# Probabilities times values: both key tiles of four heads in one block

## The edit

The second key tile's block is issued right behind the first, at h = 5, 9 and 13 and, for the last quad, at h = 1 of the next slot. Before, the blocks stood at each odd h: the first key tile at 5, 9, 13 and 1, the second at 7, 11, 15 and 3. `probs_v` itself is unchanged, and so are all other stages, their places and the other engines' programs.

```diff
-                    if h in (1, 3) and last and real(k, last[1]):
-                        probs_v(k, *last, 3, h // 2)
-                    if h % 2 and h >= 5 and attend and real(k, attend[1]):
-                        probs_v(k, *attend, (h - 5) // 4, (h - 5) // 2 % 2)
+                    if h == 1 and last and real(k, last[1]):
+                        for q in range(QT):
+                            probs_v(k, *last, 3, q)
+                    if h % 4 == 1 and h >= 5 and attend and real(k, attend[1]):
+                        for q in range(QT):
+                            probs_v(k, *attend, (h - 5) // 4, q)
```

## What the kernel has to compute

```python
x = x + _layernorm(_L0_attn_ref(_layernorm(x), Wq, Wk, Wv))
x = x + _layernorm(_L0_ffn_ref(_layernorm(x), ...))

# _L0_attn_ref, 16 heads of 8
energy = jnp.einsum('bqhd,bkhd->bhqk', q, k)
attn = jax.nn.softmax(energy / jnp.sqrt(jnp.float32(D)), axis=-1)
out = jnp.einsum('bhqk,bkhd->bqhd', attn, v).reshape(B, S, D)

# inside _L0_ffn_ref, two attentions m
scores = jnp.einsum('mbhtk,mbhsk->mbhts', q, kk) / jnp.sqrt(jnp.float32(KD))
attn = jax.nn.softmax(scores, axis=-1)
ctx = jnp.einsum('mbhts,mbhsk->mbthk', attn, v)
```

## Where the time went without the edit

| what | value |
|---|---|
| time, median of 3 runs | 974.31 us (970.23 to 974.74) |
| span of the profiled execution | 965.8 us |
| TensorE matmuls (PE) busy | 858.2 us, 89% |
| VectorE (DVE) busy | 720.0 us, 75% |
| ScalarE (ACT) busy | 634.8 us, 66% |
| share of TensorE in the chain that ended last | 58% |
| PE busy between 400 and 500 us | 96.07 us, at granted clock 1.00 |

### Profiler output for the unedited kernel

How to read it: one execution, slowest core, us unless ns; L and a number is a source line. 1 busy time by engine, 2 the same in 40 slices (tenths; PEclk the granted TensorE clock), 3 DMA queues, 4 the chain that set the end, 5 groups by cost and what they waited for, 6 DMA issues and landing times.

```text
span 965.8 us, 25195 instructions
## 1 busy us (share of the span) xinstructions
PE 858.2 (89%) x7652; PEld 507.1 (53%) x7652; DVE 720.0 (75%) x1865; ACT 634.8 (66%) x1384; POOL 264.4 (27%) x412
## 2 busy tenths in 40 slices
PE   3686789999999999999999999999999997879995
PEld 2243355555555555555555555555555554534785
DVE  7684677878787877878787878787868685754666
ACT  2266367677777777777677777776776665646652
POOL 5203313232323242223232323223222123100233
PEclk9999699999999999999999999999999998989999
DMA  5415534434253433434334352524344222220011
GB/s 151 86 32 127 99 62 81 71 68 83 50 92 57 88 61 69 79 66 74 75 68 81 60 89 50 89 49 86 59 85 67 51 51 50 52 51 3 12 39 39
DMA packets 57878, 65.18 MB, mean 67 GB/s; under 512 B 7067, under 2 KB 51740, under 8 KB 53212
## 3 DMA queue, kind: packets, MB, share of 16 engines
q1 hardware_dynamic: 57826, 64.53, 35.2%
HBM read 42.69 MB, written 20.97 MB: 66 GB/s over the span
## 4 chain that ended last, share of the span: by engine, by line
PE 58%; DMA 20%; issue 6%; DVE 6%; ACT 4%; SPq 3%; POOL 2%; DVEq 1%; POOLq 0%; ACTq 0%
PE e_ps L730 17%; DMA qs<-shiftrow 16%; PE o_ps L748 15%; PE s_ps L720 13%; DMA ks<-part_scratch 3%; PE miscX L646 3%; SPq L393 2%; DVE rowmax L1061 2%; PE miscY L671 2%; PE miscX L711 2%; PE miscY L658 2%; ACT shiftrow L860 1%; ACT probs L847 1%; PE miscY L677 1%; PE miscX L702 1%
## 5 line engine op out<-in xcount | busy, mean ns | idle before, releaser
L1061 DVE TENSOR_REDUCE rowmax<-s_ps 128x2 f32<-128x512 f32 x768 | 515.8, 687 | 181.8 <-PE s_ps L720 175.0
L847 ACT ACTIVATE probs<-e_ps 128x512 f32<-128x512 f32 x768 | 445.4, 598 | 217.1 <-PE e_ps L730 212.0
L730 PE MATMUL e_ps<-qs,ks 128*128 128x256 bf16 x1536 | 299.9, 278 | 36.4 <-DMA qs<-shiftrow 31.8
L720 PE MATMUL s_ps<-ks,qs 126*128 126x256 bf16 x1536 | 301.5, 278 | 32.8 <-DMA ks<-part_scratch 25.2
L748 PE MATMUL o_ps<-probs,vext 128*32 128x256 f32 x3072 | 247.8, 395 | 0.1
L730 PEld LDWEIGHTS e_ps<-qs,ks 128*128 128x128 bf16 x1536 | 118.8, 99 | 180.5 <-ACT probs L847 85.1
L720 PEld LDWEIGHTS s_ps<-ks,qs 126*128 126x128 bf16 x1536 | 148.9, 100 | 66.2 <-DMA ks<-part_scratch 20.4
L748 PEld LDWEIGHTS o_ps<-probs,vext 128*32 128x32 f32 x3072 | 60.7, 108 | 82.6 <-issue 77.5
L355 POOL TENSOR_TENSOR rest<-qk,parts 128x512 f32<-128x512 f32 x46 | 54.0, 1174 | 137.2 <-ACT parts L880 137.2
L363 POOL TENSOR_TENSOR parts<-rest,parts 128x512 bf16<-128x512 f32 x46 | 53.3, 1158 | 3.7
L532 POOL TENSOR_SCALAR var_epsa<-mva 128x2 f32<-128x2 f32 x16 | 3.5, 222 | 155.1 <-DVE mva L1112 155.1
(11 more groups left out here) (127 smaller groups left out, 857.2 us busy)
## 6 DMA issues: line engine op xcount, KB each, us to landing
part_scratch<-parts SPq DMA_DIRECT2D x48, 384.0 KB, 2.6
qs<-part_scratch SPq DMA_DIRECT2D x48, 192.0 KB
ks<-part_scratch SPq DMA_DIRECT2D x48, 192.0 KB
qs<-part_scratch SPq DMA_DIRECT2D x48, 128.0 KB
ks<-part_scratch SPq DMA_DIRECT2D x48, 128.0 KB
qs<-part_scratch SPq DMA_DIRECT2D x48, 64.0 KB
ks<-part_scratch SPq DMA_DIRECT2D x48, 64.0 KB
qs<-shiftrow SPq DMA_DIRECT2D x192, 4.0 KB
```

The source lines that it names most:

```text
L720: last = pe.matmul(s_ps[h % 2][:, q * T:(q + 1) * T], qs[r][0:SHIFT, h, q * 128:(q + 1) * 128], ks[r][0:SHIFT, h, :], start=True, stop=True)
L730: last = pe.matmul(e_ps[h % 2][:, q * T:(q + 1) * T], ks[r][:, h, q * 128:(q + 1) * 128], qs[r][:, h, :], start=True, stop=True)
L847: act.activation(probs[:, h, :], e_ps[h % 2][:, :], ACT.Exp).then_inc(e_done, 1)
L1061: dve.tensor_reduce(rowmax[:, h // HALF, :, h % HALF:h % HALF + 1], s_ps[h % 2][:, :].rearrange("p (q n) -> p q n", q=QT), AX_X, ALU.max). ...
```

## Expected

TensorE was taken to bound the steady part. Shift-row DMA waits left 27 us of the joints' gain of at most 54 us, and 34 us of waits for VectorE made it 7 us slower: 981 us, range 956 to 1000 us.

## Measured

New time over old: 1.0209, so slower.

The change made the kernel slower: 993.02 us (median, 990.38 to 995.62) against 972.47 us before (four runs of each), a ratio of 1.0209 with a 95% interval of 1.0178 to 1.0240. That is 20.6 us. The profiled execution has a span of 993.7 us against 965.8 us.

A forecast was written before the change was run, and what follows sets the result against it.

The forecast's parts named there:

- What a joint saves: On TensorE, joining two blocks saves 0.11 us of a return and at most 0.17 us more; at most 54 us.
- What a joint costs in waits: At scores after each joint, two buffers and four heads in a row leave 0.18 us for each of 192, 34 us.
- The way through the DMA: In about 28 of 96 half passes, waiting for the shift rows, each half grows by 0.40 us, 11 us in all.
- The other side: Transposes and projections fill TensorE's stalls wholly, DMA waits stay as few, 27 us come through: 947 us; chance of faster 0.29.

The follow-up runs named there:

- 1009: Against the changed kernel, the second key tile's block stands one head behind the first and isn't joined (h = 5 and 6, and so on): 1009.51 us, ratio 1.0421.

## Looking back

### Why the prediction was right or wrong

The direction was right and the size was not: 7 us slower were forecast, 20.6 us were measured. The main cause of the loss is the place of the joined blocks: with the same joined blocks two heads later (7, 11, 15 and 3), and nothing else altered, the kernel took 976.7 us and not 993.0 us. That is 16.4 us of the 20.6 us by the medians, 1.3 of 2.1 points by the ratios.

**What a joint saves.** The prediction took at most 0.28 us each, 54 us in all. In the trace a joined block takes 1.00 us of the chain where two took 2 x 0.57 us, and one return to scores of 0.11 us falls away: 0.25 us, 48 us in all. That step held.

**What a joint costs in waits, and where: the step that failed.** The prediction gave each of the 192 joints 0.18 us of waits that come with two score buffers and runs of four heads, 34 us, the same at every place. The place it counted only through the DMA that brings the shift rows: 11 us in the half passes that wait for it, and their savings, which leaves 27 us of the 54. For two of the four blocks, 7 to 5 and 15 to 13, it had no such term: their joints were gain. With only these two quads joined and the others as before, the kernel took 990.8 us (ratio 1.0214), the loss of the whole change with half of its joints. Worked out from that, 96 joints that save 24 us cost 24 + 21 = 45 us in waits, 0.47 us each, where the prediction's own terms make them 96 x (0.28 - 0.18) = 10 us of gain. With all the joined blocks two heads later the kernel is 0.8% (8 us) above before, though 48 us are saved and most of the waits for the DMA are gone: 56 us, 0.29 us each, at the least. So the term of 0.18 us was too small at both places, and it isn't one number. That the total still fell inside a range of 956 to 1000 us is the range's width.

What the place does was read from the traces (sums from 200 to 800 us), in two parts.

- The way through the DMA, which the prediction had. From ScalarE's save of the shift rows to the scores that waited for them it was 5.6 to 7.2 us in the changed kernel, about 6 us in most of these waits. The matmuls stood idle for it for 26.2 us before, 34.2 us in the changed kernel and 5.2 us with the blocks two heads later. All of TensorE's idle time was 28.1, 56.9 and 29.1 us in the three, so between the two places of the joined blocks the DMA is the larger part of the difference. With the row maximum cut to half the keys the changed kernel took 991.2 us and its weight loads waited 47.5 us for the DMA; with the blocks two heads later as well it was 18.0 us, and the kernel took 960.6 us. So here too the place decided.
- VectorE and GpSimd. VectorE has side work (shift, inversion, normalisation, scaling) near h = 7 and 8 and at h = 15 and 0, and before the change TensorE had a block at h = 7 and 15 meanwhile. With the block gone from there the next scores are asked for in the middle of that work. The weight loads of the plain scores waited 28.6 us for VectorE, where it was 1.0 us; but they waited 30.9 us in the kernel of 976.7 us too, so this sum doesn't tell the two places apart. The matmuls' own wait does: 6.7 us at the early place, 0.4 us at the late one, and 10.7 us with the two quads alone, whose matmuls waited for the DMA no longer than before (26.6 and 26.2 us). The shift of times also set VectorE's work against GpSimd's: the scaling `u<-ys` took 656 ns in the mean in place of 309 ns, the second part of the shift 374 ns in place of 250 ns, and VectorE's busy time was 741.0 us in place of 720.0. All kernels with the full row maximum in which `u<-ys` was long had 741 to 745 us (993, 1009, 991, 1019 and 1028 us of time); with the joined blocks two heads later it was 720.7 us. One kernel didn't fit: with the transposes moved behind the late blocks it was slow, 1007.5 us, at 715.4 us; there ScalarE waited 48.9 us for the transposes. That the collision costs the time wasn't isolated by a run, and it isn't needed for the loss: with the short row maximum `u<-ys` was back at 309 ns and the changed kernel took 991.2 us all the same.

The two parts don't add: 993.0 us with both, 990.8 us with the two quads, which leave the DMA's waits as they were, 991.2 us with VectorE relieved. Why either is enough for the whole loss stays open.

**Where the saving goes at the better place.** The waits aren't VectorE's alone: with the short row maximum and the later place the kernel took 960.6 us against 962.5 us for the kernel before with the short maximum, a tie. In the chain, ScalarE and time in which nothing shown is waited for have 8% each, where they have 4% and 6% without joints. The prediction had no term for ScalarE. That its exponentials are the limit there is argued from these shares and not shown by a run.

**The other side** (947 us, stalls filled wholly) didn't come near in any run. A guess that an earlier transpose would shorten the DMA's way was wrong too: with the joined blocks at h = 2, 6, 10 and 14 it took 1027.6 us with the transpose ahead of the block and 1019.5 us behind it, with the same waits for the DMA (27.3 and 27.1 us).

### What to carry to other kernels

A block on a busy engine can also cover what other engines do meanwhile. Before moving one, list for each of its places what the others have to do there (side work of VectorE, a collision with GpSimd, the instruction that a save stands behind), and not only what the block costs. Where engines hand work over through two buffers, time saved in one of them by longer blocks can turn into waits at the others, as it did here; try the same joint in several places before judging it, as here 977, 993 and 1019 us were one and the same work at three places, one or two heads apart. And read a weight load's wait beside the matmul's own: the weight loads' sum for VectorE was 28.6 us in the kernel of 993 us and 30.9 us in that of 977 us, the matmuls' 6.7 us and 0.4 us.

### What the runs showed that I had not expected

- The same VectorE instruction (128x128, f32) took 0.3 us or, beside a GpSimd subtraction of 1.16 us, up to 1.27 us (`u<-ys`, least 252 ns, most 1270 ns in the changed kernel; at most 348 ns before). It was long once in each trip of the loop. In the rows read, 0.1 us decides that: the subtraction began 0.30 us behind the first scaling in the kernel before, and 0.20 us behind it in the one with two quads joined.
- A row maximum over half as many elements took 424 ns and not half of 684 ns, so 260 ns for the 256 elements that were left out.
- Eight matmuls to four column groups of TensorE took 0.57 us of the chain, sixteen 1.00 us: the second eight add 0.43 us.
